# A language-model tower: softmax maxima in two reductions instead of four, and four pieces of VectorE and ScalarE work moved within the turn of its last attention phase

## The chip, the cores and the metric

The kernel runs on one core of a Trainium2 chip. The metric is the device time of one execution in microseconds (us). TensorE does the matrix products (fp32 products, some of them in the rounded form fp32r), VectorE and ScalarE the elementwise work and the reductions, GpSimd (POOL) a few small operations and the indirect transfers, and SyncE (SP) issues most transfers. Each engine works through its own instructions in their written order and waits on semaphores for the others.

## The reference

32 sequences of 128 tokens, 192 features. Two layers: a soft mixture of 64 experts in the first, a routed choice of one of 8 experts in the second.

```python
h = _L0_tok_ref(x, mask, ...)                          # embedding, layer norm
h = h + _L0_attn_ref(_layernorm(h), Wq, Wk, Wv)        # causal attention, 8 x 512
h = h + _L0_ffn_ref(_layernorm(h), phi, w1, ...)       # dispatch to slots, experts, combine
h = h + _L1_attn_ref(_layernorm(h), w_qkv, w_proj, b)  # 12 heads of 16, with rotation
h = h + _L1_ffn_ref(_layernorm(h), router_w, ...)      # top-1 router, capacity, experts
```

What the change touches computes the following, for each block of 128 tokens:

```python
C = jax.nn.softmax(logits.reshape(bsz, m, n * p), axis=-1)
Y = jnp.einsum('bsd,bms->bmd', Ys, C)                  # end of the soft mixture
...
attn = jnp.einsum('bhid,bhjd->bhij', q, k)
attn = jax.nn.softmax(attn, axis=-1)
out = jnp.einsum('bhij,bhjd->bhid', attn, v)
...
expert_gate = jnp.max(router_probs, axis=-1)
expert_index = jnp.argmax(router_probs, axis=-1)
position_in_expert = (jnp.cumsum(expert_mask, axis=0) * expert_mask).astype(jnp.int32)
```

## The kernel before

The program has four phases: the tower up to the slots' sums, the 64 experts of the first layer, `combine_phase`, and the 8 experts of the second layer. The change lies in `combine_phase` alone. That phase runs 38 turns (`t` = 0 to 37) over the 32 blocks. It is a software pipeline written out by hand: every engine has a function `turn`, and its arguments say which block is at which stage in turn `t`. Block `n` = t + 1 gets its combine weights, `y` = t its combine product Y and its fourth layer norm, `q` = t - 1 its q, k, v, the rotation and the scores, `a` = t - 2 its softmax and the heads' outputs, and `p` = t - 3 its projection and its fifth layer norm. The router works on pairs of blocks: `r` (logits) in odd turns from 5 on, `z` (counts) in even turns from 6 on, `w` (scatter of the rows) in odd turns from 7 on. "Even turn" and "odd turn" below mean these two kinds. A stage is skipped where its block doesn't exist; `past(eng, sem, value)` is a wait that guards a buffer's reuse.

The order on the engines in a turn, with the names of the trace:

* TensorE: Y of `y` (16 products from `slot_out_and_one`, L1431), q, k, v of `q` (L60), projection of `p`, then for `r` the turning of `x_rows` (L1458) or for `z` the counts, turning of `probs` (L1473), turning of q and k (L1481, waits for `h_all` of `p`), for `r` the router's product, turning of `x` (L1497), scores (L1511), turning of the heads' inverse sums (L1519), the heads' outputs (L1528). Y first waits for the combine weights (`C_exp`) and for `x4_split` of the turn before, as its PSUM bank also holds the turned `x`.
* ScalarE: the twelve exponentials of `a` (L1548; each is followed by a read of its accumulator), v of `q` (L1557), for `r` the copy of the turned rows (L1563), for `z` the router's exponential (L1567), three copies of the turned probs (L1573), the copy of q and k (`headsT_kq`, L1578), the copy of the turned x to `x4T_hi` (L1583), `exp_combine(n)` (`combineT`, L1540), the copy of the turned inverse sums (`head_invT`, L1589).
* VectorE: the negated head maxima of `a` (`head_neg_max`, L1655), `place(w)` (L1641 to L1648) or `choose(z)` (L1620 to L1625), `oT` (L1667), `less_max(n)` (`slot_logits` less their maximum, L1606), `row_inv` and `h_all` of `y` and its statistics (L1672 to L1679), rotation (L1690 to L1695), `x` (L1701, L1702), for `z` `read_counts`, `h_all` of `p` and its statistics (L1708 to L1713), `head_inv` and `head_inv_wide` (L1717, L1718), for `r` `read_logits` (`router_neg_max`, `router_less_max`, L1613, L1614), `x4T_lo` and `x4T_hi_over_lo` (L1725, L1727; the split that releases the next Y), `x_rows` (L1733).

GpSimd raises the variances to the power -1/2 and, for `w`, scatters the rows once `place` has given their places. SP loads the next blocks' slot outputs and logits a turn ahead and stores `h_all`.

`head_neg_max` is [128, 4, 3]: `s` = 4 groups of rows by `g` = 3 groups of heads. The scores of `s` lie in PSUM bank 4 + s, 384 columns each. `S_done` counts four per turn, one for each `s`. `less_max` has 1024 columns, and so has `exp_combine`.

Of the kernel before, what the change touches and what calls it, by code (L numbers as in the profile page):

```python
# [24 lines left out]
ALU = mybir.AluOpType  # L25
ACT = mybir.ActivationFunctionType
AX_X = mybir.AxisListType.X
ds = bass.ds

P = 128  # L30
# [15 lines left out]
TAG = 2  # L46
# [1213 lines left out]
def combine_phase(nc, ins, T, out, early, large, sem_of):  # L1260
# [3 lines left out]
    with ExitStack() as ctx:  # L1264
# [78 lines left out]
        with nc.Block() as block:  # L1343
# [191 lines left out]
            def _(act):  # L1535
# [6 lines left out]
                def turn(t, u, n, y, q, a, p, r, z, w):  # L1542
                    if a is not None:
                        for s in range(4):
                            act.wait_ge(S["head_max"], 4 * a + s + 1)
                            past(act, S["einv_ready"], a)
                            for g in range(3):
                                last = act.activation(pr[:, s, g, :], bank[:, 4 + s, g * P:(g + 1) * P], ACT.Exp,  # L1548
                                                      bias=nmx[:, s, g:g + 1], accum_out=esum[:, s, g:g + 1])
                            last.then_inc(S["S_exp"], 1)  # L1550
# [24 lines left out]
                    if q is not None:  # L1575
                        act.wait_ge(S["qkT_done"], q + 1)
                        past(act, S["S_done"], 4 * q)
                        act.activation(kqT[:], bank[:, 1:3, 0:3 * P], ACT.Copy).then_inc(S["qk_took"], 1)  # L1578
                    if y is not None:
                        act.wait_ge(S["x4T_done"], y + 1)  # L1580

                        past(act, S["v_done"], y)
                        act.activation(x4hi[:], x4T, ACT.Copy).then_inc(S["x4_hi_ready"], 1)  # L1583
                    if n is not None:
                        exp_combine(n)
                    if a is not None:
# [14 lines left out]
            def _(dve):  # L1601
# [48 lines left out]
                def turn(t, u, n, y, q, a, p, r, z, w):  # L1650
                    if a is not None:
                        past(dve, S["S_exp"], 4 * a)
                        for s in range(4):
                            dve.wait_ge(S["S_done"], 4 * a + s + 1)
                            dve.tensor_reduce(nmx[:, s, :], bank[:, 4 + s, 0:3 * P]  # L1655
                                              .rearrange("p (g n) -> p g n", g=3), AX_X, ALU.max,
                                              negate=True).then_inc(S["head_max"], 1)
                    if w is not None:
                        place(w)
                    if z is not None:  # L1660
                        choose(z)
                    if p is not None:
# [4 lines left out]
                        dve.tensor_tensor(oT[:], head_out, einvT[:], ALU.mult).then_inc(S["o_ready"], 1)  # L1667
                    if n is not None:
                        less_max(n)
                    if y is not None:  # L1670
# [49 lines left out]
                    if r is not None:  # L1720
                        read_logits(r)
                    if y is not None:
                        dve.wait_ge(S["x4_hi_ready"], y + 1)
# [4 lines left out]
                                                 x4T[:, P:2 * P], ALU.mult, ALU.add).then_inc(S["x4_split"], 1)  # L1728
                    if p is not None:
                        dve.wait_ge(S["ln5_rstd"], p + 1)  # L1730

                        past(dve, scattered[p // 2 % 3], 32 * (p // 6))
                        dve.tensor_scalar(x5[p // 2 % 3][:, p % 2, TAG:], h[:, p, :], mv[:, 1, 0:1], rs[:, 1:2],  # L1733
                                          ALU.subtract, ALU.mult).then_inc(S["x5_ready"], 1)
                    if t == NB + 5:
# [78 lines left out]
```

## Time and profile before

| what | value |
|---|---|
| median of 3 runs | 1485.96 us (1482.24 to 1486.81) |
| profiled execution | 1482.24 us, with a span of 1480.4 us |
| busy share of the span | TensorE 89%, VectorE 69%, ScalarE 64%, POOL 18% |
| mean granted clock of TensorE | 0.963 |
| `combine_phase` | from about 917 us to about 1315 us of the span |

A busy share is the time in which an engine had an instruction under way. It is a mean over all phases. The timeline gives single instructions: start, duration, engine, line, what is written and read, how often in a row, and in brackets how long the engine was idle before and which instruction of another engine released it.

### The profile page before, as it was taken

The numbers are of one execution on the slowest core, as the hardware profiler recorded it, in microseconds if no ns is written. First come the engines' busy times: TensorE is split into PE (matmuls) and PEld (weight loads), VectorE is DVE, ScalarE is ACT, GpSimd is POOL, SyncE is SP. The second block draws the span as 40 slices with busy tenths as digits, with TensorE's granted clock in tenths as the row PEclk, the third lists the DMA queues.
The fourth block names the chain that finished last, engine by engine and source line by source line (L and its number), as shares of the span: only waits on it lengthen the run. The fifth ranks groups of instructions, "written<-read, shape, count | busy, mean of one in ns | idle before, by whom it ended". The sixth has DMA issues, their size and how long they took to land. (4 is left out here: it accounts for less than half of the span.)

```text
span 1480.4 us, 29535 instructions
## 1 busy us (share of the span) xinstructions
PE 1319.7 (89%) x8968; PEld 1178.8 (80%) x8968; DVE 1014.8 (69%) x2967; ACT 940.8 (64%) x2197; POOL 261.4 (18%) x284
## 2 busy tenths in 40 slices
PE   1789999986799999999999997799999999839995
PEld 1578888875699999999999996688888888728995
DVE  6787777543777777777777772688888988732331
ACT  1377778875566666666666663578777777725451
POOL 5331100000111111111111110012212122120435
PEclk9799999999799999999999998899999999978998
DMA  7036666577466666666666665444444447015542
GB/s 207 22 108 154 154 153 151 144 170 179 134 182 198 185 197 184 196 187 194 188 192 191 191 182 190 134 122 150 134 146 129 138 133 213 21 41 143 135 83 20
DMA packets 202707, 221.14 MB, mean 149 GB/s; under 512 B 30068, under 2 KB 169402, under 8 KB 202608
## 3 DMA queue, kind: packets, MB, share of 16 engines
q1 hardware_dynamic: 170032, 180.15, 44.1%
q10 hardware_dynamic: 24896, 32.80, 6.6%
q0 software_dynamic: 7680, 6.95, 2.5%
q8 instruction: 52, 0.85, 0.2%
q14 instruction: 47, 0.39, 0.1%
HBM read 142.46 MB, written 79.90 MB: 150 GB/s over the span
## 5 line engine op out<-in xcount | busy, mean ns | idle before, releaser
L1092 PE MATMUL bank<-e_w,e_h_full 128*128 128x192 f32 x1920 | 324.5, 326 | 0.3
L1092 PEld LDWEIGHTS bank<-e_w,e_h_full 128*128 128x128 f32 x1920 | 310.6, 190 | 1.2 <-ACT e_h_full L1153 0.8
L1153 ACT ACTIVATE e_h_full<-bank,e_b 128x512 f32<-128x512 f32 x240 | 165.2, 689 | 198.3 <-PE bank L60 198.3
L1030 POOL TENSOR_TENSOR e_ln_rstd<-e_ln_var_eps,minus_half 128x4 f32<-128x4 f32 x64 | 64.9, 1014 | 520.3 <-DVE e_ln_var_eps L1203 520.3
L1548 ACT ACTIVATE probs<-bank,head_neg_max 128x128 f32<-128x128 f32 x384 | 134.7, 401 | 0.5 <-DVE head_neg_max L1655 0.5
L1210 DVE TENSOR_SCALAR e_rows<-e_slot_sums,e_ln_mean_var,e_ln_rstd 128x192 f32<-128x192 f32 x256 | 79.9, 376 | 76.3 <-POOL e_ln_rstd L1030 76.3
L1126 ACT ACTIVATE e_x_full<-bank,e_ln_shift,e_ln_gain 128x512 f32<-128x512 f32 x128 | 92.7, 774 | 53.7 <-PE bank L1065 50.3
L859 PE MATMUL bank<-x,dispatch_weights 128*128 128x193 f32 x512 | 98.3, 336 | 15.6 <-ACT slot_stage L717 15.0
L60 PE MATMUL bank<-e_x_hi,e_w1hi 128*128 128x512 f32 x240 | 106.5, 444 | 6.3 <-DVE e_w1lo L1189 4.0
L1431 PE MATMUL bank<-slot_out_and_one,combineT 128*128 128x193 f32 x512 | 97.3, 344 | 12.5 <-DMA slot_out_and_one<-slot_outputs 10.8
L602 DVE TENSOR_REDUCE column_neg_max<-bank 128x4 f32<-128x512 f32 x64 | 44.2, 691 | 87.8 <-PE bank L60 82.5
L1431 PEld LDWEIGHTS bank<-slot_out_and_one,combineT 128*128 128x128 f32 x512 | 87.9, 198 | 19.1 <-issue 19.1
L1065 PE MATMUL bank<-ident,e_rows 128*128 128x128 f32 x576 | 78.2, 281 | 26.4 <-DMA e_rows<-routed_inputs 15.0
L859 PEld LDWEIGHTS bank<-x,dispatch_weights 128*128 128x128 f32 x512 | 84.2, 194 | 19.4 <-issue 19.4
L1065 PEld LDWEIGHTS bank<-ident,e_rows 128*128 128x128 f32 x576 | 69.8, 145 | 37.0 <-DMA e_rows<-routed_inputs 15.3
L1230 DVE TENSOR_TENSOR e_stage<-bank,e_b 128x768 f32<-128x768 f32 x64 | 61.3, 958 | 49.8 <-PE bank L1092 49.8
L60 PE MATMUL bank<-e_x_hi,e_w1lo 128*128 128x512 f32 x240 | 95.4, 398 | 0.0
L60 PE MATMUL bank<-e_x_hi_over_lo,e_w1hi 128*128 128x512 f32 x240 | 95.4, 397 | 0.0
L60 PE MATMUL bank<-e_x_lo,e_w1hi 128*128 128x512 f32 x240 | 95.2, 397 | 0.0
L60 PE MATMUL bank<-e_x_hi_over_lo,e_w1lo 128*128 128x512 f32 x240 | 95.0, 396 | 0.0
L1548 ACT ACTIVATION_READ_ACCUMULATOR probs<-bank,head_neg_max 128x1 f32 x384 | 92.9, 242 | 0.0
L697 ACT ACTIVATE slot_exp<-bank,column_neg_max 128x128 f32<-128x128 f32 x256 | 73.1, 376 | 14.8 <-DVE column_neg_max L602 14.8
(241 smaller groups left out, 2992.8 us busy)
## 6 DMA issues: line engine op xcount, KB each, us to landing
slot_sums<-slot_stage SPq DMA_DIRECT2D x64, 386.0 KB
e_slot_sums<-slot_sums SPq DMA_DIRECT2D x64, 386.0 KB, 3.6
slot_outputs<-e_stage ACTq DMA_DIRECT2D x64, 384.0 KB, 3.4
slot_out_and_one<-slot_outputs SPq DMA_DIRECT2D x32, 768.0 KB
e_w<-in_w SPq DMA_DIRECT2D x64, 288.0 KB, 2.9
slot_logits<-kept_logits SPq DMA_DIRECT2D x64, 256.0 KB
slot_logits<-slot_logits SPq DMA_DIRECT2D x32, 512.0 KB, 3.5
e_w1raw<-in_w SPq DMA_DIRECT2D x80, 192.0 KB, 2.8
```

What stands on the lines that cost most here:

```text
L60: last = pe.matmul(out, w, m, start=n == 0, stop=n == len(pairs) - 1, **kw)
L697: last = act.activation(ls[:, n % 2, js], logits_bank(n)[:, js], ACT.Exp, bias=nmc[:, n % 2, j:j + 1])
L859: last = pe.matmul(U[:, j // 2, j % 2, :], disp[:, n % 2, j * P:(j + 1) * P], x3[n // NC % 3][:, j, 0:1 + D], start=True, stop=True)
L1030: pool.tensor_tensor(rs[u][:], ve[u][:], half[:], ALU.pow).then_inc(rstd_ready, 1)
L1065: last = pe.transpose(bank[:, k, j * P:(j + 1) * P], rows[u][:, j, k * P:(k + 1) * P], ident[:])
L1092: last = pe.matmul(ybank(u)[:, j // 2, (j % 2) * D:(j % 2 + 1) * D], hf[:, k, js], w2s[u][:, k, :], start=k == 0, stop=k == MT - 1)
L1126: last = act.activation(xf[:, k, :], bank[:, k, :], ACT.Identity, bias=lnb[:, k, ds(n, 1)], scale=lng[:, k, ds(n, 1)])
L1153: act.activation(hf[:, m, :], hbank(u, m), act_fn, bias=b1s[:, m, ds(n, 1)]).then_inc(acted, 1)
L1210: last = dve.tensor_scalar(rows[u][:, j, 0:D], sums[u][:, j, 1:], mv[u][:, j, 0:1], rs[u][:, j:j + 1], ALU.subtract, ALU.mult)
L1230: dve.tensor_tensor(ysum[u][:].rearrange("p (a c) d -> p a c d", a=2), ybank(u).rearrange("p a (c d) -> p a c d", c=2), b2s[u][:].unsqueez ...
L1431: last = pe.matmul(bank[:, 0, 0:D + 1], cT[:, c, :], ysb[u][:, c, :], start=c == 0, stop=c == NC - 1)
L1548: last = act.activation(pr[:, s, g, :], bank[:, 4 + s, g * P:(g + 1) * P], ACT.Exp, bias=nmx[:, s, g:g + 1], accum_out=esum[:, s, g:g + 1])
```

## The change

The head maxima are taken over two `s` at a time, so in two instructions in place of four, and ScalarE's exponentials wait for the one that holds their `s`. On ScalarE `exp_combine(n)` stands ahead of the copy to `x4T_hi`. On VectorE `less_max(n)` moves from the turn's start to behind `read_logits(r)`; `place` and `choose` move there too, from the next turn's start to the end of the turn in which `read_counts` and `read_logits` ran, so that they are called with `z` and `r`; and `x_rows` moves ahead of `x4T_lo` and `x4T_hi_over_lo`. The functions themselves stay as they are.

```diff
@@ ScalarE, turn
                         for s in range(4):
-                            act.wait_ge(S["head_max"], 4 * a + s + 1)
+                            act.wait_ge(S["head_max"], 2 * a + s // 2 + 1)
...
                         act.activation(kqT[:], bank[:, 1:3, 0:3 * P], ACT.Copy).then_inc(S["qk_took"], 1)
+                    if n is not None:
+                        exp_combine(n)
                     if y is not None:
                         act.wait_ge(S["x4T_done"], y + 1)
 
                         past(act, S["v_done"], y)
                         act.activation(x4hi[:], x4T, ACT.Copy).then_inc(S["x4_hi_ready"], 1)
-                    if n is not None:
-                        exp_combine(n)
@@ VectorE, turn
                     if a is not None:
                         past(dve, S["S_exp"], 4 * a)
-                        for s in range(4):
-                            dve.wait_ge(S["S_done"], 4 * a + s + 1)
-                            dve.tensor_reduce(nmx[:, s, :], bank[:, 4 + s, 0:3 * P]
-                                              .rearrange("p (g n) -> p g n", g=3), AX_X, ALU.max,
+                        for k in range(2):
+                            dve.wait_ge(S["S_done"], 4 * a + 2 * k + 2)
+                            dve.tensor_reduce(nmx[:, 2 * k:2 * k + 2, :], bank[:, 4 + 2 * k:6 + 2 * k, 0:3 * P]
+                                              .rearrange("p s (g n) -> p s g n", g=3), AX_X, ALU.max,
                                               negate=True).then_inc(S["head_max"], 1)
-                    if w is not None:
-                        place(w)
-                    if z is not None:
-                        choose(z)
...
-                    if n is not None:
-                        less_max(n)
...
                     if r is not None:
                         read_logits(r)
+                    if n is not None:
+                        less_max(n)
+                    if z is not None:
+                        place(z)
+                    if r is not None:
+                        choose(r)
+                    if p is not None:
+                        dve.wait_ge(S["ln5_rstd"], p + 1)
+
+                        past(dve, scattered[p // 2 % 3], 32 * (p // 6))
+                        dve.tensor_scalar(x5[p // 2 % 3][:, p % 2, TAG:], h[:, p, :], mv[:, 1, 0:1], rs[:, 1:2],
+                                          ALU.subtract, ALU.mult).then_inc(S["x5_ready"], 1)
                     if y is not None:
                         dve.wait_ge(S["x4_hi_ready"], y + 1)
...
                                                  x4T[:, P:2 * P], ALU.mult, ALU.add).then_inc(S["x4_split"], 1)
-                    if p is not None:
-                        dve.wait_ge(S["ln5_rstd"], p + 1)
-
-                        past(dve, scattered[p // 2 % 3], 32 * (p // 6))
-                        dve.tensor_scalar(x5[p // 2 % 3][:, p % 2, TAG:], h[:, p, :], mv[:, 1, 0:1], rs[:, 1:2],
-                                          ALU.subtract, ALU.mult).then_inc(S["x5_ready"], 1)
```

## Rows read from the trace of the kernel before

**Rows 1.** The page's head and its part 1: busy us, share, instructions.
```profile
span 1480.4 us, 29535 instructions
...
PE 1319.7 (89%) x8968; PEld 1178.8 (80%) x8968; DVE 1014.8 (69%) x2967; ACT 940.8 (64%) x2197; POOL 261.4 (18%) x284
```

**Rows 2.** Table of stretches: stretch, length, busy by engine, clock, DMA share, GB/s.
```profile
1105.27:1116.66 11.39, 10.27 (x109) 9.34 (x108) 10.24 (x35) 8.73 (x35) 1.84 (x4) 1.00 0.45 130
```

**Rows 3.** Timeline, an even turn: start us, us, engine, line, operation.
```profile
1102.38 2.89 PE L1431 MATMUL bank<-slot_out_and_one,combineT 128*128 128x193 f32 x16
...
1109.37 0.35 DVE L1708 TENSOR_TENSOR h_all<-bank,h_all 128x192 f32<-128x192 f32 x1
...
1109.87 0.85 PE L1481 MATMUL bank<-ident,qk_padded 128*128 128x128 f32 x6 [0.44 <-DVE h_all L1708]
...
1110.85 0.55 DVE L1718 COPY head_inv_wide<-head_inv 128x384 f32<-128x384 f32 x1
...
1111.46 0.38 ACT L1583 ACTIVATE x4T_hi<-bank 128x256 fp32r<-128x256 f32 x1
...
1111.73 1.06 ACT L1540 ACTIVATE combineT<-slot_logits 128x1024 f32<-128x1024 f32 x1
1111.87 0.29 DVE L1725 TENSOR_TENSOR x4T_lo<-bank,x4T_hi 128x128 fp32r<-128x128 f32 x1 [0.47 <-ACT x4T_hi L1583]
1112.08 0.34 DVE L1727 SCALAR_TENSOR_TENSOR x4T_hi_over_lo<-x4T_hi,minus_upper,bank 128x128 fp32r<-128x128 f32 x1
...
1112.65 1.95 DVE L1655 TENSOR_REDUCE head_neg_max<-bank 128x3 f32<-128x384 f32 x4
...
1113.77 2.89 PE L1431 MATMUL bank<-slot_out_and_one,combineT 128*128 128x193 f32 x16
```

**Rows 4.** Timeline, the start of the next, odd turn.
```profile
1113.47 0.36 ACT L1548 ACTIVATE probs<-bank,head_neg_max 128x128 f32<-128x128 f32 x1
...
1114.52 0.17 DVE L1641 TENSOR_TENSOR row_by_expert<-row_by_expert,onehot 128x16 f32<-128x16 f32 x1
...
1115.19 0.56 DVE L1667 TENSOR_TENSOR oT<-bank,head_invT 128x384 f32<-128x384 f32 x1
...
1115.66 1.22 DVE L1606 TENSOR_TENSOR slot_logits<-slot_logits,token_neg_max_rows 128x1024 f32<-128x1024 f32 x1
...
1116.79 0.16 DVE L1672 RECIPROCAL row_inv<-bank 128x1 f32<-128x1 f32 x1
...
1117.49 0.28 ACT L1548 ACTIVATION_READ_ACCUMULATOR probs<-bank,head_neg_max 128x1 f32 x1
...
1118.74 0.52 PEld L1458 LDWEIGHTS bank<-ident,x_rows 128*128 128x128 f32 x4
```

**Rows 5.** Timeline, the end of that odd turn and the next start.
```profile
1120.86 0.84 PE L1481 MATMUL bank<-ident,qk_padded 128*128 128x128 f32 x6
...
1122.63 0.17 DVE L1613 TENSOR_REDUCE router_neg_max<-bank 128x2 f32<-128x16 f32 x1 [0.24 <-PE bank L60]
1122.84 0.17 DVE L1614 TENSOR_TENSOR router_less_max<-bank,router_neg_max 128x16 f32<-128x16 f32 x1
...
1125.32 2.89 PE L1431 MATMUL bank<-slot_out_and_one,combineT 128*128 128x193 f32 x16
...
1126.04 0.17 DVE L1620 SCALAR_TENSOR_TENSOR ranked<-router_less_max,rank 128x16 f32<-128x16 f32 x1
...
1126.77 0.56 DVE L1667 TENSOR_TENSOR oT<-bank,head_invT 128x384 f32<-128x384 f32 x1
```

**Rows 6.** Timeline, turns 0 and 1.
```profile
928.99 0.31 DVE L1702 TENSOR_SCALAR x<-h_all,ln_mean_var,ln_rstd 128x64 f32<-128x64 f32 x1
...
931.51 4.78 PE L1431 MATMUL bank<-slot_out_and_one,combineT 128*128 128x193 f32 x16 [1.47 <-ACT combineT L1540]
```

**Rows 7.** Groups of instructions, by line: duration or busy time and mean.
```profile
L1655 DVE TENSOR_REDUCE head_neg_max<-bank x128: 547/549/559, 942.7 to 1296.2; 128x3 f32<-128x384 f32 x128
...
L602 DVE TENSOR_REDUCE column_neg_max<-bank 128x4 f32<-128x512 f32 x64 | 44.2, 691 | 87.8 <-PE bank L60 82.5
```

## The prediction

> **What bounds the kernel now.** I read the head of the page first: a span of 1480.4 us, with TensorE busy for 89% of it, VectorE 69%, ScalarE 64% [rows 1]. The edit touches only the last attention phase, so what counts is that phase's own period, not these averages. The table of stretches gives it: one even turn, from the end of one combine product Y to the end of the next, takes 11.39 us, in which TensorE is busy 10.27 and VectorE 10.24 at a granted clock of 1.00, the upper level, 2.4 GHz [rows 2]. Two engines are nearly full, so the order inside the turn decides. That order is in the timeline, read for one even turn [rows 3], the start of the next, odd one [rows 4] and the odd one's end [rows 5].
>
> Call the end of Y "zero". In the even turn it is 1102.38 + 2.89 = 1105.27, in the odd one 1113.77 + 2.89 = 1116.66 and in the next 1125.32 + 2.89 = 1128.21 [rows 3, 5]. So an even turn takes 11.39, an odd one 11.55, a pair 22.94. From zero the reader is to see three things.
> 1. VectorE works almost without a gap from row_inv to head_inv_wide, which starts at 5.58 in the even turn [rows 3]. TensorE waits for it once, 0.44 us for h_all ahead of the turning of q and k (even turns only; in the odd one that row has no wait) [rows 3, 5].
> 2. The chain x4T_hi (ScalarE), x4T_lo and x4T_hi_over_lo (VectorE) ends at 1112.08 + 0.34 = 1112.42, and the next Y, whose first matmul needs x4_split of the turn before, starts at 1113.77: slack 1.35 us [rows 3]. Y starts at 8.50 from zero in the even turn and at 1125.32 - 1116.66 = 8.66 in the odd one.
> 3. While TensorE runs Y, VectorE runs reduces, place or choose, oT and less_max (1.22 us), and row_inv starts at 1116.79, 0.13 after Y's end, just when less_max would let it (1115.66 + 1.22 = 1116.88, consecutive instructions overlapping by about 0.09) [rows 4]. So these parts, between Y's start and end, cost next to nothing today.
>
> **The reduces.** Four reduces of 384 columns become two of 768. One takes 549 ns alone, four 1.95 us [rows 3, 7]. The trace has no 768-column reduce. A 512-column reduce of PSUM takes 691 ns [rows 7], so 142 ns for 128 columns more; 384 more make 0.43, and 0.549 + 0.43 = 0.98 us. Bounds: 0.69 (the 512-column one) and 1.10 (two of the old). I take 0.97. Two together: about 1.8 us, so VectorE saves some 0.15 per turn. This is under Y, hence worth nothing by itself. The other side: the first exponential now waits for a reduce of two heads, 0.42 us later than for one; today it starts 0.82 after the first reduce (1113.47 against 1112.65), with 0.27 of cover [rows 3, 4], and the twelve end at 1117.49 + 0.28 = 1117.77, 0.97 before TensorE takes up what waits for them (1118.74) [rows 4]. Alone, then, the reduces are hidden on both sides.
>
> The row on that is as above, 549 ns for 384 columns. The Trainium skill, "VectorE: DVE Perf Modes", section "Rules for kernel authors", advises to minimize the number of chained vector operations, and its cost table counts 120 cycles plus the columns for a PSUM source; an estimate from it is 4 x 0.525 = 2.10 against 2 x 0.925 = 1.85 us, a saving of 0.25 a turn. By it this part would be a gain; where it lies decides.
>
> **The moved parts.** less_max, place and choose leave the stretch under Y. less_max(n) now stands behind read_logits, ahead of x4T_lo. And on ScalarE exp_combine(n) (1.05 us) now stands ahead of the x4T_hi copy. exp_combine waits for less_max, x4T_hi is queued behind it, x4T_lo and x4T_hi_over_lo wait for x4T_hi, the next Y waits for these, and VectorE's next reduces are queued behind them. That is a new serial chain that closes on itself: Y's end, VectorE's work to head_inv_wide, less_max, exp_combine, x4T_hi, the split, Y.
>
> Even turn, from zero: head_inv_wide starts at 5.58; its like, oT, lets the next start 0.47 later (1115.19, 1115.66) [rows 4], so less_max runs 6.05 to 7.27. Hand-over to ScalarE 0.05 (x4T_lo started 0.03 after x4T_hi ended [rows 3]); exp_combine 7.32 to 8.38; x4T_hi starts 0.11 before that end, as the two overlap today, and ends at 8.65; x4T_lo 8.68; x4T_hi_over_lo 8.89 to 9.23; Y 0.15 later, the hand-over seen from h_all to TensorE (1109.72, 1109.87) [rows 3]: 9.38. Against 8.50 that is +0.88; the period is 12.27.
>
> Place costs 0.67 (1114.52 to 1115.19), choose 0.73 (1126.04 to 1126.77) [rows 4, 5], x_rows about 0.3 (from 1112.33, if like oT it lets it start 0.09 before x4T_hi_over_lo ends, to the reduces at 1112.65 [rows 3]). They stand in VectorE's gap between less_max and x4T_hi, 8.68 - 7.27 = 1.4 us, and cost nothing; without that cover they would cost 1.0. POOL's two scatters hang on place, which comes earlier, so nothing is late there. SP's loads of logits wait for exp_combine but have a whole turn: 8.38 against 1111.73 + 1.06 - 1105.27 = 7.52, hidden.
>
> Odd turn. First what the late split does to the exponentials: the reduces now stand directly behind x4T_hi_over_lo and start some 0.26 after it does, at 9.15; first maxima 10.12; exponentials 10.17 to 14.47 (they take 4.30 today); less the period, 2.20 from the next zero, and 0.05 to TensorE: 2.25, where it begins at 1118.74 - 1116.66 = 2.08 today [rows 4]. So TensorE is late by 0.17, behind it the turning of x_rows and of probs, q and k, and the router. In even turns the 0.44 wait for h_all swallows that. In odd turns no wait does, and the router's result comes 0.17 later, for which router_neg_max waits (0.24 today) [rows 5]. So less_max, right behind router_less_max, starts at about 1122.84 + 0.12 - 1116.66 + 0.17 = 6.47, and by the same steps the split ends at 9.65 and Y starts at 9.80, against 8.66: +1.14.
>
> **The sum.** Turns 5 to 30 are 13 pairs at 0.88 + 1.14 = 2.02: 26.3 us. Turn 0: the second x instruction starts at 928.99, less_max 929.21 to 930.43, exp_combine to 931.54, x4T_hi to 931.81, split to 932.39, Y 932.54 against 931.51 [rows 6]: +1.0. Turns 1 to 4 lack read_counts, and the first of them more; their chain is the same but begins earlier, beside other waits, so I put each a little under the even turn, at 0.75: 3.0. Turns 31 to 33 have no less_max, only the later first exponential (0.0 to 0.4 each): 0.5. Together 30.8 us. On the profiled execution's own 1482.24 us (span 1480.4 and 1.84 around it) this gives 1513.0; that execution was the fastest of the three shown, 3.7 below their median 1485.96. Counted from the median it is 1516.8. I take 1515.
>
> **The rivals.**
> *Faster: the start of the turn is what matters.* VectorE has less between the scores and row_inv, so oT and h_all come early and TensorE's 0.44 us in 13 even turns goes: 5.7 us; with 0.15 from the reduces in 32 turns, 4.8, the time is 1482.24 - 10.5 = 1471.7. For it: VectorE is as full as TensorE [rows 2]. Against: row_inv is bound by Y's end anyway [rows 4], and the split would have to arrive less than 1.35 us later than now; I count 9.23 - (1112.42 - 1105.27) = 2.1. It decides at that 1.35. Chance 0.06.
> *No change: TensorE sets the time, and what VectorE and ScalarE do is behind it.* For it: TensorE works 89% of the span [rows 1]. The time would be 1486. Against: TensorE waits for VectorE within the turn already, and its Y has a direct wait on the split. The Trainium skill, "Perfetto Trace Analysis", section "Identifying Performance Opportunities", says that improving a kernel generally means improving the most contended engine; by that rule an edit that leaves TensorE's work as it is would leave the time. Chance 0.05.
> *Slower, by less:* in case the added chain is only partly exposed, because hand-overs are shorter and the odd turns' 0.17 doesn't arise: 26 x 0.6 + 2 = 18 us, 1500 to 1504. Chance 0.09.
> *Slower, by more: the late maxima rule too.* If the 768-column reduce takes 1.10 and TensorE takes the exponentials up later, the 0.17 becomes over 0.44 and even turns pay as well: 26 x 1.35 + 5 = 40 us, 1522 to 1527. Chance 0.12.
>
> **How the numbers follow.** My forecast (the new chain alone, 1505 to 1521) has 0.68. The range takes in both other slower cases: 1501 to 1527. Under 0.3% (4.5 us) a measurement of this kernel can't be told from no change. Slower holds 0.68 + 0.09 + 0.12 = 0.89, same 0.05, faster 0.06.
>
> **What the changed profile would show.** Two 768-column reduces a turn at 0.97 us; Y to Y 12.3 in even and 12.7 us in odd turns; x4T_hi starting right behind exp_combine, and exp_combine waiting about 1 us for less_max; TensorE idle 0.8 to 1.0 us ahead of Y, with x4T_hi_over_lo as its releaser; row_inv waiting for Y with VectorE idle before it; VectorE's idle time ahead of x4T_lo under 0.5. I am wrong if Y still starts directly behind the heads' outputs, or if exp_combine finds less_max done; wrong in size if place or choose reach past x4T_hi, or if TensorE waits for the exponentials in even turns too.

## The result, and the profile after

| what | before | after |
|---|---|---|
| median | 1485.08 us (4 runs, 1482.24 to 1486.81) | 1511.21 us (4 runs, 1509.54 to 1511.80) |
| ratio after / before | | 1.0178 [1.0156, 1.0200] |
| span of the profiled execution | 1480.4 us | 1510.8 us |
| mean granted clock of TensorE | 0.963 | 0.962 |

The change makes the kernel 26 us slower. The head of the page after, to be laid beside [rows 1] (busy us, share, instructions):

```profile
span 1510.8 us, 29471 instructions
...
PE 1323.4 (88%) x8968; PEld 1179.3 (78%) x8968; DVE 1010.5 (67%) x2903; ACT 939.4 (62%) x2197; POOL 252.7 (17%) x284
```

The engines have nearly the same work: VectorE is 4 us less busy and TensorE 4 us more, while the span is 30 us longer. So the time has gone into waiting. The table of stretches shows it for an odd turn and the even one behind it (stretch, length, busy by engine, clock, DMA share, GB/s); the even one answers to [rows 2]:

```profile
1111.85:1124.21 12.36, 11.16 (x117) 10.18 (x116) 10.14 (x30) 9.10 (x36) 1.10 (x2) 1.00 0.41 127
1124.21:1136.31 12.10, 10.42 (x109) 9.32 (x108) 10.10 (x32) 8.73 (x36) 3.24 (x5) 1.00 0.47 132
```

The even turn took 11.39 us and takes 12.10, with TensorE busy 10.42 where it was 10.27, VectorE 10.10 where it was 10.24, and the clock at its upper level, 2.4 GHz, in both. The timeline of that even turn, whose zero is 1124.21, answers to [rows 3]:

```profile
1124.25 0.17 DVE L1666 RECIPROCAL row_inv<-bank 128x1 f32<-128x1 f32 x1 [0.85 <-PE bank L1431]
...
1128.69 0.84 PE L1481 MATMUL bank<-ident,qk_padded 128*128 128x128 f32 x6 [0.21 <-DVE h_all L1702]
...
1129.67 0.55 DVE L1712 COPY head_inv_wide<-head_inv 128x384 f32<-128x384 f32 x1
1130.14 1.22 DVE L1606 TENSOR_TENSOR slot_logits<-slot_logits,token_neg_max_rows 128x1024 f32<-128x1024 f32 x1
...
1131.39 1.06 ACT L1540 ACTIVATE combineT<-slot_logits 128x1024 f32<-128x1024 f32 x1 [1.00 <-DVE slot_logits L1606]
...
1132.35 0.37 ACT L1585 ACTIVATE x4T_hi<-bank 128x256 fp32r<-128x256 f32 x1
...
1132.75 0.29 DVE L1731 TENSOR_TENSOR x4T_lo<-bank,x4T_hi 128x128 fp32r<-128x128 f32 x1 [0.45 <-ACT x4T_hi L1585]
1132.96 0.34 DVE L1733 SCALAR_TENSOR_TENSOR x4T_hi_over_lo<-x4T_hi,minus_upper,bank 128x128 fp32r<-128x128 f32 x1
...
1133.45 2.86 PE L1431 MATMUL bank<-slot_out_and_one,combineT 128*128 128x193 f32 x16 [0.79 <-DVE x4T_hi_over_lo L1733]
```

Read it from the bottom up. Y waits 0.79 us for `x4T_hi_over_lo`, which had 1.35 us to spare before. That waits for `x4T_hi`, which stands on ScalarE right behind `combineT`. That one in turn finds `less_max` not done and waits 1.00. `less_max` is directly behind VectorE's work of the turn, and that work began when Y of the turn before ended (first row). The chain closes on itself, so its length is the turn's period. For the whole phase, the waits (who <- for whom: us, times, largest):

```profile
ACT combineT L1540 <- DVE slot_logits L1606: 53.2, 30, 15.6
DVE row_inv L1666 <- PE bank L1431: 36.8, 32, 5.2
PE bank L1431 <- DVE x4T_hi_over_lo L1733: 27.5, 31, 2.7
DVE x4T_lo L1731 <- ACT x4T_hi L1585: 17.5, 31, 1.4
```

**Where the 30.4 us of span lie.** Y of turn 0 starts at 922.01 before and at 926.04 after: +4.0 us in code that the edit doesn't touch, so this is the difference of two executions. From there to Y of turn 6, 65.50 and 72.93: +7.4. From Y of turn 6 to the last `row_inv`, 25 turns, 289.8 (987.51 to 1277.3) and 309.1 (998.97 to 1308.1): +19.3, or 0.77 a turn. The rest is -0.3. Without the 4.0 ahead of the phase 26.4 us are left, near the 26.1 by which the medians differ. The stretch of 25 turns serves below as the measure of every kernel ("25 turns"), as the start-up and the first phases vary by some us from one execution to the next.

### The profile page after: what moved, and what is told of

Its sections match the earlier page's. It is cut to its first block and busy times, and to the rows that moved or that the text cites. A ratio compares the mean times of both kernels' runs of the same rounds, so it can differ in the third digit from the quotient of the medians.

```text
span 1510.8 us, 29471 instructions
## 1 busy us (share of the span) xinstructions
PE 1323.4 (88%) x8968; PEld 1179.3 (78%) x8968; DVE 1010.5 (67%) x2903; ACT 939.4 (62%) x2197; POOL 252.7 (17%) x284
## 5 line engine op out<-in xcount | busy, mean ns | idle before, releaser
L1548 ACT ACTIVATION_READ_ACCUMULATOR probs<-bank,head_neg_max 128x1 f32 x384 | 88.5, 230 | 0.0
L1384 POOL TENSOR_TENSOR ln_rstd<-ln_var_eps,minus_half 128x1 f32<-128x1 f32 x64 | 34.9, 546 | 313.7 <-DVE ln_var_eps L1673 206.4
## 6 DMA issues: line engine op xcount, KB each, us to landing
e_w<-in_w SPq DMA_DIRECT2D x64, 288.0 KB, 3.0
```

## The experiments

The kernels went in three groups, each with its own runs of the kernel before beside it (medians 1486.24 for the four that undo a part, 1496.22 for scatter_late and those with "only" in their names, 1497.20 for the last three of the table), so ratios are what may be compared across groups. In the traces that difference lies ahead of the phase: Y of turn 0 starts at 922.7 to 924.0 us in the four kernels that undo a part, and at 931 to 936 in the other seven. "From after" or "from before" says which kernel the edit starts from. All of it in one table:

| kernel | from | median | ratio to before | 25 turns, us |
|---|---|---|---|---|
| before | | | 1 | 289.8 |
| after | | 1511.21 | 1.0178 [1.0156, 1.0200] | 309.1 |
| places_back | after | 1512.88 | 1.0182 [1.0148, 1.0215] | 309.7 |
| act_back | after | 1497.37 | 1.0086 [1.0055, 1.0116] | 296.0 |
| less_back | after | 1493.02 | 1.0047 [1.0029, 1.0066] | 294.2 |
| both_back | after | 1492.14 | 1.0042 [1.0024, 1.0060] | 295.9 |
| act_only | before | 1513.11 | 1.0107 [1.0090, 1.0124] | 305.8 |
| merge_only | before | 1495.49 | 0.9987 [0.9971, 1.0002] | 287.3 |
| less_only | before | 1494.67 | 0.9986 [0.9974, 0.9997] | 287.3 |
| scatter_late | both_back | 1502.11 | 1.0044 [1.0022, 1.0066] | 293.8 |
| scatter_mid | both_back | 1494.66 | 0.9983 [0.9964, 1.0003] | 288.0 |
| less_first | both_back | 1494.88 | 0.9983 [0.9963, 1.0003] | 286.9 |
| less_late | before | 1492.74 | 0.9976 [0.9956, 0.9997] | 287.2 |

### Undo one part of the change

**places_back**: `place` and `choose` at the turn's start again.

```diff
+                    if w is not None:
+                        place(w)
+                    if z is not None:
+                        choose(z)
                     if p is not None:
...
                         less_max(n)
-                    if z is not None:
-                        place(z)
-                    if r is not None:
-                        choose(r)
```

> The changed kernel, but place and choose are back at the start of the turn, behind the reduces. Theory A: in the tail they lay in VectorE's wait for x4T_hi, and at the start 0.7 us of them go into the 0.85 us that row_inv waits for Y; so no change, 1511 (1509 to 1513). Theory B: 0.7 us a turn for 30 turns comes back, about 1490 to 1495. Theory C: no change.

Nothing changes (309.7 against 309.1). Their new place was free, as VectorE waits there for `x4T_hi` anyway; so was the old one, ahead of `row_inv`, which waits 0.85 us for Y in after.

**act_back**: `exp_combine` behind the copy to `x4T_hi` again.

```diff
-                    if n is not None:
-                        exp_combine(n)
                     if y is not None:
...
                         act.activation(x4hi[:], x4T, ACT.Copy).then_inc(S["x4_hi_ready"], 1)
+                    if n is not None:
+                        exp_combine(n)
```

> The changed kernel, but on ScalarE the copy to x4T_hi stands ahead of exp_combine again. Theory A (the serial chain less_max, exp_combine, x4T_hi, split, Y makes the loss): the split no longer waits for the exponential, only for VectorE to reach it. In the changed trace x_rows starts at 1107.47, so x4T_lo could start at 1107.76 and not 1108.30 (even turn), and 1120.17 and not 1120.66 (odd): 0.5 us a turn comes back, Y 0.5 earlier, time about 1495 (1492 to 1499), ratio to before about 1.007. Theory B (place and choose at VectorE's tail make the loss): x4T_hi is early but VectorE still comes late, so 1507 to 1511. Theory C (late exponentials after the merged reduces): no change, 1511.

As expected: of the 19.3 us in the 25 turns, 13.1 go. The timeline of one turn and two starts of Y show what the rest is:

```profile
1163.46 1.06 ACT L1540 ACTIVATE combineT<-slot_logits 128x1024 f32<-128x1024 f32 x1 [1.09 <-DVE slot_logits L1606]
1163.99 0.38 DVE L1726 TENSOR_SCALAR x_rows<-h_all,ln_mean_var,ln_rstd 128x192 f32<-128x192 f32 x1
1164.29 0.28 DVE L1731 TENSOR_TENSOR x4T_lo<-bank,x4T_hi 128x128 fp32r<-128x128 f32 x1
...
1211.80 2.87 PE L1431 MATMUL bank<-slot_out_and_one,combineT 128*128 128x193 f32 x16 [0.24 <-DVE x4T_hi_over_lo L1733]
...
1223.66 2.86 PE L1431 MATMUL bank<-slot_out_and_one,combineT 128*128 128x193 f32 x16 [0.36 <-DVE x4T_hi_over_lo L1733]
```

`x4T_lo` now has no wait for ScalarE in its row; it follows on VectorE behind `less_max`, `place` and `x_rows`. So the split is late by VectorE's own queue, and Y waits 0.24 to 0.36 for it. With ScalarE's order back, the pieces that were free in after are on the path: what hides a moved piece is itself part of the change. less_late, the last kernel of the table, confirms it. It differs from act_back only in that `place`, `choose` and `x_rows` have their old places, and its 25 turns take 287.2 for act_back's 296.0.

**less_back** (`less_max` ahead of `row_inv` again) and **both_back** (this and act_back's edit together).

```diff
+                    if n is not None:
+                        less_max(n)
                     if y is not None:
                         dve.wait_ge(S["Y_done"], y + 1)
...
                         read_logits(r)
-                    if n is not None:
-                        less_max(n)
```

> The changed kernel, but less_max(n) is back ahead of row_inv; exp_combine stays ahead of x4T_hi. Theory A: exp_combine finds its input ready and runs while TensorE turns x and makes the scores; the split comes at about 8.1 us after Y's end, under TensorE's own 8.4, so Y starts directly behind the heads' outputs again. The loss is gone, and since less_max now ends ahead of Y's end, row_inv starts 0.1 us earlier per turn than in the kernel before: about 1482.5 (1479 to 1486), ratio 0.998. Theory B: VectorE's tail still holds place or choose, 0.7 us a turn, so about 1500. Theory C: 1511.

> The changed kernel with less_max(n) back ahead of row_inv and x4T_hi back ahead of exp_combine; what stays of the change are the merged reduces, place and choose at the tail, and x_rows ahead of the split. Theory A: as with less_max alone back, about 1482.5, within 0.1% of that kernel, as exp_combine was no longer on the path. Theory B: about 1500. Theory C: 1511.

The size is missed in both. The chain is gone in both: Y follows directly behind the heads' outputs, and less_back's even turns take 11.27 us. But the ratios are 1.0047 and 1.0042 where 0.998 was expected. The missing time is in the odd turns, all in one row. The timeline of both_back at the start of an odd turn:

```profile
1163.90 1.81 DVE L1655 TENSOR_REDUCE head_neg_max<-bank 128x6 f32<-128x768 f32 x2
1163.97 0.86 PE L1528 MATMUL bank<-probsT,v_padded 128*32 128x128 f32 x24
1164.04 1.04 POOL L1393 DMA_INDIRECT routed_inputs<-x_rows,to_i  x1 [1.63 <-DVE to_i L1648]
...
1165.38 0.98 POOL L1393 DMA_INDIRECT routed_inputs<-x_rows,to_i  x1 [0.30 <-issue]
...
1166.90 0.56 DVE L1663 TENSOR_TENSOR oT<-bank,head_invT 128x384 f32<-128x384 f32 x1 [1.18 <-remote]
```

`oT` needs the heads' outputs, which end at 1163.97 + 0.86 = 1164.83, and `head_invT`, which ScalarE has done at 1164.57, and VectorE is free at 1165.71; yet it starts at 1166.90, 0.54 after GpSimd's second scatter has ended (1166.36). This comes in 14 odd turns and makes 16.9 us of idle time of VectorE (9.0 in less_back). In after, the heads' outputs ended at 1108.21 and the scatters began at 1108.35, so there this wait does not occur: it belongs to these mixed kernels and is no part of the change's own loss.

### Do one part of it alone

**act_only**: the kernel before with act_back's edit the other way round.

```diff
+                    if n is not None:
+                        exp_combine(n)
                     if y is not None:
...
                         act.activation(x4hi[:], x4T, ACT.Copy).then_inc(S["x4_hi_ready"], 1)
-                    if n is not None:
-                        exp_combine(n)
```

> The kernel before with exp_combine ahead of x4T_hi on ScalarE alone; less_max is early, so exp_combine waits for nothing. Theory A, followed on the kernel before: the copy to x4T_hi comes 1.0 us later, behind it the split, x_rows and the reduces, and there VectorE still has place or choose, oT and less_max ahead of row_inv: 12.3 us from row_inv to row_inv against 11.4 and 11.55, so +0.85 a turn, 1507 to 1512, ratio 1.016. Rival F (the wait of exp_combine for less_max is what costs, the order on ScalarE alone costs nothing as the split keeps 0.3 us of slack to Y): 1485.

The way in which it costs is as expected, the size is under it (1.0107 for 1.016). 25 turns take 305.8, so in the kernel before ScalarE's order alone costs 16.0 us. The timeline of act_only shows how, and where the expectation was too high:

```profile
1105.28 0.16 DVE L1672 RECIPROCAL row_inv<-bank 128x1 f32<-128x1 f32 x1
...
1111.29 1.05 ACT L1540 ACTIVATE combineT<-slot_logits 128x1024 f32<-128x1024 f32 x1
...
1112.65 0.29 DVE L1725 TENSOR_TENSOR x4T_lo<-bank,x4T_hi 128x128 fp32r<-128x128 f32 x1 [1.41 <-ACT x4T_hi L1585]
...
1113.60 2.89 PE L1431 MATMUL bank<-slot_out_and_one,combineT 128*128 128x193 f32 x16
...
1116.40 1.22 DVE L1606 TENSOR_TENSOR slot_logits<-slot_logits,token_neg_max_rows 128x1024 f32<-128x1024 f32 x1
1117.53 0.16 DVE L1672 RECIPROCAL row_inv<-bank 128x1 f32<-128x1 f32 x1
...
1124.54 0.29 DVE L1725 TENSOR_TENSOR x4T_lo<-bank,x4T_hi 128x128 fp32r<-128x128 f32 x1 [0.79 <-ACT x4T_hi L1585]
```

`exp_combine` has no wait here, as `less_max` is long done, and still it stands 1.05 us in the way of `x4T_hi`. The even turn (`row_inv` to `row_inv`) takes 12.25, where before it took 11.36 (1105.43 to 1116.79): +0.89. The odd turn grows by 0.37 alone. There the wait ahead of `x4T_lo` is 0.79, not 1.41: `x4T_hi` has the turned x to wait for in any case, and part of `exp_combine` fits in ahead of it.

This is another chain than that of after. Y does not wait for the split here: the split ends at 1113.20, Y starts 0.40 later, and TensorE is never idle ahead of Y in the 25 turns. What is late is `row_inv`: the reduces, `place`, `oT` and `less_max` all stand behind the late split, and `row_inv` starts 1.04 us after Y's end (1116.49). So the 16.0 us are no share of after's 19.3. In less_back ScalarE has the same order, with `place` or `choose` out of that stretch and the reduces merged, and its even turns lose nothing.

**merge_only**: the kernel before with two reductions of 768 columns in place of four of 384. **less_only**: the kernel before with `less_max` behind `read_logits`.

```diff
@@ merge_only
-                            act.wait_ge(S["head_max"], 4 * a + s + 1)
+                            act.wait_ge(S["head_max"], 2 * a + s // 2 + 1)
...
-                        for s in range(4):
-                            dve.wait_ge(S["S_done"], 4 * a + s + 1)
+                        for k in range(2):
+                            dve.wait_ge(S["S_done"], 4 * a + 2 * k + 2)
@@ less_only
-                    if n is not None:
-                        less_max(n)
                     if y is not None:
                         dve.wait_ge(S["Y_done"], y + 1)
...
                         read_logits(r)
+                    if n is not None:
+                        less_max(n)
```

> The kernel before with the two merged reductions alone. Theory A: they save VectorE 0.15 us a turn, of which up to 0.1 counts, since less_max ended 0.1 after Y there; the exponentials start later inside their slack. 1481 to 1485, ratio 0.998 to 1.000. Theory C (late exponentials make the loss): slower by 10 us or more.

> The kernel before with less_max(n) moved behind read_logits alone, ahead of the split. Theory A: x4T_hi is not behind exp_combine, the split ends at 7.6 us and exp_combine at 8.2 us after row_inv, both under the 8.3 at which TensorE is free for Y; row_inv is freed from less_max and comes 0.1 us earlier a turn. 1480 to 1485, ratio 0.998. Rival (less_max at the tail costs its 1.2 us a turn, whatever ScalarE's order): 1500 or more.

Both as expected. By the whole time neither can be told from the kernel before with much confidence (the interval of the one just includes 1, that of the other just doesn't); in the 25 turns both take 2.5 us less. So neither of these parts does harm alone. In particular `less_max` may stand late on VectorE so long as `exp_combine` stands behind `x4T_hi`.

### What holds oT in the odd turns

**scatter_late**: both_back with GpSimd's scatters behind both powers. The theory was that `less_max`, which reads two tensors in SBUF and stands directly behind `oT`, meets the scatters, and that whoever comes second is held.

```diff
+                    if y is not None:
+                        rsqrt(0, y)
+                    if p is not None:
+                        rsqrt(1, p)
                     if w is not None:
...
                                 oob_is_err=False).then_inc(scattered[w % 3], 16)
-                    if y is not None:
-                        rsqrt(0, y)
-                    if p is not None:
-                        rsqrt(1, p)
```

> The kernel both_back, but GpSimd issues the two scatters of a pair behind its two powers of the turn instead of ahead of them. Theory D (new, from the traces of less_back and both_back, where oT of the odd turns stood still for 0.7 to 1.2 us until 0.5 us after the second scatter ended): VectorE's less_max reads two SBUF operands, stands directly behind oT, and meets the scatters, which the early place brought forward; whoever comes second is held. Then with the scatters at about 6 us after Y's end no oT is idle (16 us in all in both_back), odd turns fall from 12.1 or more to 11.4, and the time is 1481 to 1484, ratio 0.998. Rival E (oT waits for something else that the tail's order made late, such as head_invT or a load): oT stays idle and the time stays at 1492.

A miss: `oT` is free, as forecast, but the ratio stays at 1.0044. The timeline says why:

```profile
1162.02 0.95 PE L1511 MATMUL bank<-headsT_kq 16*128 16x128 f32 x24 [0.35 <-DVE router_less_max L1614]
...
1162.72 0.97 POOL L1397 DMA_INDIRECT routed_inputs<-x_rows,to_i  x1 [0.30 <-issue]
...
1164.34 1.82 DVE L1655 TENSOR_REDUCE head_neg_max<-bank 128x6 f32<-128x768 f32 x2 [0.87 <-PE bank L1511]
1164.40 0.49 ACT L1589 ACTIVATE head_invT<-bank 128x384 f32<-128x384 f32 x1 [1.36 <-PE bank L1519]
```

The scatters now lie over the scores, and it is the reduces (VectorE) and `head_invT` (ScalarE) that start 0.65 to 0.71 after the second scatter's end (1163.69), 0.87 and 1.36 us idle. The wait went along with the scatters, to instructions with no `less_max` behind them, and both wait for a result of TensorE. So the next theory was a signal of TensorE that is seen late.

**less_first**: both_back with `less_max` directly behind the reduces, `oT` behind it. Here the rival was a port of VectorE: if GpSimd kept VectorE out of its data, `less_max` would wait just as `oT` did. **scatter_mid**: both_back with the scatters between the two powers.

```diff
@@ less_first
+                    if n is not None:
+                        less_max(n)
                     if p is not None:
...
                         dve.tensor_tensor(oT[:], head_out, einvT[:], ALU.mult).then_inc(S["o_ready"], 1)
-                    if n is not None:
-                        less_max(n)
@@ scatter_mid
+                    if y is not None:
+                        rsqrt(0, y)
                     if w is not None:
...
-                    if y is not None:
-                        rsqrt(0, y)
                     if p is not None:
```

> The kernel both_back with less_max ahead of oT instead of behind it. In both_back oT of the odd turns was held for 1.2 us, until 0.5 us after the second scatter. Theory D (VectorE's port is taken by the scatter: less_max, with two SBUF operands, can't start beside it): less_max itself is now held, from about 1.7 us after the reduces' start to 0.5 us after the second scatter; odd turns stay at 12.1 us and more, time as both_back, ratio 1.004. Theory G (the heads' signal from TensorE reaches VectorE late while GpSimd scatters; less_max waits for no signal of TensorE): less_max starts directly behind the reduces, and oT behind it at the time at which it was let go before; odd turns 11.5, ratio 0.998.

> The kernel both_back with the two scatters between GpSimd's two powers, so at about 2 to 4.5 us after Y's end, where TensorE runs the projection, the turning of x_rows and of probs, and ScalarE waits for these. Theory G: ScalarE's copies of the turned rows or probs start up to 1 us after TensorE ended, where they start 0.04 after it in the kernel before. Theory D: nothing of TensorE's is late, but a VectorE instruction with two SBUF operands (the sum to qk_padded) is held or the scatter gets longer. In both oT is free: ratio 0.998 to 1.003.

The timeline of less_first:

```profile
1143.14 1.82 DVE L1655 TENSOR_REDUCE head_neg_max<-bank 128x6 f32<-128x768 f32 x2
1143.27 1.04 POOL L1393 DMA_INDIRECT routed_inputs<-x_rows,to_i  x1 [1.43 <-DVE to_i L1648]
...
1144.62 0.97 POOL L1393 DMA_INDIRECT routed_inputs<-x_rows,to_i  x1 [0.30 <-issue]
...
1144.88 1.22 DVE L1606 TENSOR_TENSOR slot_logits<-slot_logits,token_neg_max_rows 128x1024 f32<-128x1024 f32 x1
1146.20 0.56 DVE L1665 TENSOR_TENSOR oT<-bank,head_invT 128x384 f32<-128x384 f32 x1
1147.13 0.17 DVE L1668 RECIPROCAL row_inv<-bank 128x1 f32<-128x1 f32 x1 [0.37 <-PE bank L1431]
```

`less_max` starts right behind the reduces, while the second scatter runs, and takes its usual 1.22 us. So VectorE is not kept out of its work; late is what `oT` waits for. In the 14 odd turns in which it follows the scatters, `oT` starts 0.53 to 0.63 us after the second one's end, as in both_back (0.52 to 0.64), although `less_max` now stands ahead of it. `less_max` fills the time, and both_back's loss is gone (286.9 for 295.9). Then the timeline of scatter_mid:

```profile
1156.15 0.60 PE L1458 MATMUL bank<-ident,x_rows 128*128 128x128 f32 x4
...
1156.36 1.04 POOL L1395 DMA_INDIRECT routed_inputs<-x_rows,to_i  x1 [0.24 <-issue]
...
1156.78 0.60 ACT L1563 ACTIVATE x5T<-bank 128x512 f32<-128x512 f32 x1 [1.11 <-PE bank L1458]
```

Here a product of TensorE ends (1156.75) in the middle of a scatter and ScalarE takes its result up 0.03 later. So scatters do not hold up every signal of TensorE. What tells the held ones (heads' outputs, scores, inverse sums) from this one stays open.

### The version that the runs point to

**less_late**: the kernel before with merge_only's and less_only's edits together.

> The kernel before with the merged reductions and less_max late; place, choose, x_rows and ScalarE's order stay. Candidate for a version faster than both. Theory A: exp_combine ends by 8.3 us after row_inv, TensorE is free for Y at 8.3; row_inv starts 0.04 after Y's end in all turns and the maxima no longer count: 11.27 and 11.46 us a turn, 0.1 less than the kernel before, as each of the two edits gave alone; together no more than that, 2.5 to 4 us, ratio 0.998. Rival: the two gains add, 5 to 6 us, 0.996.

0.9976 [0.9956, 0.9997]: clearly faster than after, and faster than before by an interval that just leaves out 1. The two gains do not add: 287.2 in the 25 turns, where each alone had 287.3. Both bring `row_inv` up to Y's end (0.13 to 0.17 behind it in before, 0.04 in less_only and less_late, 0.04 to 0.08 in merge_only), and that can be had once.

## Why the prediction was right in its direction, and where its steps missed

**The new chain: right, and shown.** Every link stands in the rows above: `combineT` waits 1.00 us (1.63 in the odd turn ahead of it) for `less_max`, `x4T_hi` starts right behind it, TensorE is idle 0.79 and 0.85 ahead of Y and released by `x4T_hi_over_lo`, `row_inv` waits for Y, and the wait ahead of `x4T_lo` is 0.45 and 0.40. That the chain, not the rest of the edit, costs the time is shown by removal from both ends: without ScalarE's part 13.1 of 19.3 us go, and without `less_max`'s the even turns are down from 12.10 to 11.27. less_first is the cleanest case. It takes `less_max` and ScalarE's order out of the change, keeps the merged reduces and the new places of `place`, `choose` and `x_rows`, and doesn't lose time on `oT`: its 25 turns take 286.9, less than before's 289.8. act_only's 16.0 us are no proof of this chain, as they come about in another way.

**Even turn: predicted +0.88, measured +0.74.** This is Y's start from zero, 9.24 where it was 8.50. Every link came 0.12 to 0.14 earlier than forecast: `head_inv_wide` at 1129.67 - 1124.21 = 5.46 from zero (forecast 5.58), `less_max` 5.93 (6.05), `combineT` 7.18 (7.32), Y 9.24 (9.38). The distances between the links were right to 0.02. The term that was mis-sized is the first: I had put `less_max`'s leaving the stretch under Y at nothing, because `row_inv` is bound by Y's end. It was bound by `less_max`. In the even turn of before, `less_max` ended at 1104.30 + 1.22 = 1105.52 and `row_inv` followed, 0.16 after Y's end at 1105.27; in the odd turn it was 0.13 [rows 4]:

```profile
1105.43 0.16 DVE L1672 RECIPROCAL row_inv<-bank 128x1 f32<-128x1 f32 x1
```

Now it starts 0.04 after Y (1124.25). The row of before had no wait in it, which was the sign; over the phase VectorE's wait for Y was 8.1 us in 7 instances before and is 36.8 in 32 now. That 0.1 us a turn is also what less_only gains.

**Odd turn: predicted +1.14, measured +0.84.** 0.1 of the 0.3 is the same term. The step that failed is "in odd turns no wait does". TensorE did take up the exponentials as late as I had worked out:

```profile
1114.10 0.42 PEld L1458 LDWEIGHTS bank<-ident,x_rows 128*128 128x128 f32 x4
...
1115.47 0.35 DVE L1702 TENSOR_TENSOR h_all<-bank,h_all 128x192 f32<-128x192 f32 x1
...
1115.97 0.84 PE L1481 MATMUL bank<-ident,qk_padded 128*128 128x128 f32 x6
...
1117.75 0.17 DVE L1613 TENSOR_REDUCE router_neg_max<-bank 128x2 f32<-128x16 f32 x1 [0.24 <-PE bank L60]
1118.05 1.22 DVE L1606 TENSOR_TENSOR slot_logits<-slot_logits,token_neg_max_rows 128x1024 f32<-128x1024 f32 x1
1119.30 1.06 ACT L1540 ACTIVATE combineT<-slot_logits 128x1024 f32<-128x1024 f32 x1 [1.63 <-DVE slot_logits L1606]
```

That is 1114.10 - 1111.85 = 2.25 from zero, forecast 2.25, before 2.08. But L1481 starts 4.12 from zero, where before it was 1120.86 - 1116.66 = 4.20: not later, but 0.08 earlier. It starts 0.15 after `h_all` ends (1115.82), and in before too it stood 0.15 behind `h_all`, which ended at 1120.71:

```profile
1120.36 0.35 DVE L1708 TENSOR_TENSOR h_all<-bank,h_all 128x192 f32<-128x192 f32 x1
```

The odd turn had the same wait for `h_all`; the row showed none because in the records TensorE's products before it end only at 1119.34 + 1.47 = 1120.81, 0.05 ahead of it. So the 0.17 was swallowed in odd turns too, the router's result came at 5.90 for 5.97 before, and `less_max` started at 6.20 for my 6.47. The pair is +1.52 us where I had +2.02 (0.74 + 0.84, less 2 x 0.03 as Y itself takes 2.86 for 2.89).

**The reduces: right.** 0.949 us for 768 columns (0.97 forecast), two in 1.81:

```profile
L1655 DVE TENSOR_REDUCE head_neg_max<-bank x64: 946/949/957, 949.8 to 1326.7; 128x6 f32<-128x768 f32 x64
```

The saving under Y is worth nothing directly, but merge_only's 25 turns are 2.5 us shorter, which "hidden on both sides" didn't have; the prediction's faster rival had counted on 4.8 from it in 32 turns. The Trainium skill, "VectorE: DVE Perf Modes", section "The TRN2 errata — SBUF-src ops pay a fixed extra latency per instruction", counts 120 cycles plus the columns for a PSUM source. The prediction's estimate from it was 0.925 us for this reduce; the trace has 0.949, so 0.02 more.

**Place, choose, x_rows: right** as far as they were forecast (places_back); act_back showed that their cover is made by the other half of the change.

**The start-up: the clock was left out.** Turns 0 to 5 were to cost 1.0 + 3.0 + 1.14 = 5.1 us; Y of turn 0 to Y of turn 6 grew by 7.4. The first three Ys took 4.41, 4.78 and 4.24 us before, at a mean granted clock of 0.64, 0.59 and 0.67, and 5.48, 4.98 and 5.49 after, at 0.50, 0.57 and 0.50 (0.50 is the lower level, 1.2 GHz). That is 2.5 us of the 7.4, and the other 4.9 are near the 5.1. One of those Ys, in after:

```profile
937.69 4.98 PE L1431 MATMUL bank<-slot_out_and_one,combineT 128*128 128x193 f32 x16 [2.73 <-DVE x4T_hi_over_lo L1733]
```

It takes 4.98 where a Y in the steady turns takes 2.86. In both kernels TensorE had been idle for about 11 us ahead of the first of them, waiting for slot outputs, so no wait of the new chain explains that one's 1.07 us. Over all thirteen traces the three Ys together take 15.6 to 16.0 us in the four kernels with ScalarE's new order, and 13.2 to 15.6 in the nine others, with merge_only at 15.6. So they can be that long without the edit; whether its longer waits make it likelier is open.

**The sum: in part luck.** The forecast's 30.8 us and the 30.4 of the profiled pair agree because errors cancel. In turns 6 to 30 the forecast was 26.3 - 1.14 = 25.2, and 19.3 were measured: 5.9 too much. At the phase's end it was 0.5 and -0.3: 0.8 too much. The start-up was 2.3 too little, and 4.0 are plain variation ahead of the phase. The medians moved by 26.1, where 1515 had counted on 29.0 from 1485.96.

**The rivals.** "No change" falls: TensorE's busy time moved by 0.3% and the time by 1.8%. The rule quoted there, from the Trainium skill, "Perfetto Trace Analysis", section "Identifying Performance Opportunities", does not carry this case: what sets the time is a chain over three engines, none of which is full. "Faster" falls too, at the bound that it named: the split came 8.75 + 0.34 - 7.15 = 1.94 us later, over the 1.35 of slack. "Slower, by less" had a sound half: the odd turns' 0.17 does not reach the router's result. "Slower, by more" falls at its first condition: the reduce took 0.949 us, not 1.10, and TensorE took up the exponentials 0.17 later in the odd turn, not over 0.44.

## What to carry to other kernels

Moving an instruction that waits is a change to everything queued behind it: ask, on each engine that it is moved on, which short result (here `x4T_hi`, 0.37 us) now stands behind a long one (1.06 us) and whether the next turn's first instruction hangs on it. A slack read from the timeline (1.35 us) is spent by the sum over all engines on the new chain, so add them up before trusting the busy shares. And an instruction whose row shows no idle time may still be bound by another engine; compare its start with the end of each thing that it waits for, since that is where the steps for the even and the odd turn were mis-sized. Last, one part of a change tried alone shows what it costs in that kernel, and not its share of the whole: read from the rows whether it is the same chain.

## What the runs showed of the hardware

**A scatter beside less_max takes 0.7 us longer.** The timeline of the kernel before, during the `less_max` of [rows 4]:

```profile
1116.04 1.75 POOL L1393 DMA_INDIRECT routed_inputs<-x_rows,to_i  x1 [4.62 <-DVE to_i L1648]
```

Of the 16 first scatters of a pair in before, 12 start while `less_max` runs and take 1.67 to 1.76 us; three, in turns without `less_max`, take 1.04. The last, 1.73, starts while VectorE has L1738 (1316.47, 1.75 us), again a TENSOR_TENSOR on two tensors in SBUF. With `less_max` moved away (less_only), the same twelve scatters take 1.04 to 1.06, and the last one, again beside L1738, 1.74. From `less_max`'s end (1116.88) to the scatter's end (1117.79) is 0.91 us, nearly a whole scatter, as if it had begun its main work only then; the records don't show that. The Trainium skill, "SBUF — State Buffer", section "SBUF: two separate sides", states that VectorE and GpSimd share a port pair, which a VectorE instruction with two SBUF inputs takes against a GpSimd instruction that reads SBUF, and whoever is first keeps the other out. The scatter's 1.75 agrees with it; less_first's `less_max`, which starts 0.26 after a scatter and takes its usual 1.22, does not show the reverse. It costs nothing here that the rows show: GpSimd's power stands behind the scatters and is done at 1119.08 + 0.59 = 1119.67, 0.18 before VectorE comes to the `x` that needs it (1119.85).

**A result can be taken up late beside two scatters.** With the two scatters over the heads' outputs (both_back) or over the scores (scatter_late), the engine that needs the result starts, in the rows above, only 0.54 to 0.71 us after the second scatter's end, with 0.87 to 1.36 us of idle time. In scatter_late the results are TensorE's; for `oT`, which also needs ScalarE's `head_invT`, that it is TensorE's is the likely reading. In scatter_mid a product that ends during the first of the two scatters is seen after 0.03 us. What makes the difference is open.
